# Moving the z projection of a two-pass state-space scan from the first pass to the second, with more buffers for the decay factors

## The chip, the cores and the metric

The kernel runs on all 8 cores of one Trainium2 chip, each core with one sequence of a batch of 8. The metric is the device time in microseconds (us) of the slowest core. Each core has a matrix engine (TensorE, PE in the profile; PEld is its weight load), a vector engine (VectorE, DVE), an activation engine (ScalarE, ACT), GpSimd (POOL) and SyncE (SP), which in this part of the kernel only issues DMA transfers.

## The reference, cut to what matters

Two layers, each an attention-like block and a feed-forward block. The change touches only the attention-like block of layer 1, a bidirectional Mamba layer. Per sequence (2048 tokens here) and per direction (m1 forward, m2 on the reversed sequence):

```
xz = h @ Win;  x, z = split(xz)                  # 1024 channels each
x  = silu(causal_conv4(x) + bconv)
dbc = x @ Wx                                     # 32 for dt, 16 for B, 16 for C
dt = softplus(dbc[..., :32] @ Wdt + bdt)
dA = exp(dt * A)                                 # 16 states per channel
h_t = dA_t * h_{t-1} + dt * B * x                # scan over the tokens
y  = sum over n of C_t * h_t
y  = (y + Dp * x) * silu(z)
out = y @ Wout                                   # 512 columns per direction
```

## The kernel before

Channels lie on partitions: 1024 channels are KT = 8 tiles of 128, called dt 0 to 7, and 2048 tokens are NQ = 4 chunks of QC = 512. `emit_dir` runs twice (two directions), each with 4 chunks in order, so there are 8 chunks of work, one after the other. There is no planner: every engine has its own in-order list of instructions, and the order is the order in which the closures are handed to `b.t` (PE), `b.v` (DVE), `b.s` (ACT), `b.g` (POOL) and `b.y` (SP). A semaphore per engine (sT, sV, sS) counts finished operations; a wait without a number waits for everything handed to that engine so far.

A chunk has these stages:

- Stage 1 (`_s1_t`, `_s1_v`, `_s1_s`), for each dt: PE multiplies h by a tile of Win in a group of 8 matmuls (L200, out of WINS); DVE does the convolution into the one tile XCC (L1428 to L1441); ACT does Silu into XS_CH (L1448); PE adds the tile's part of dbc (L1408). In PE's list the order is group(dt), L1408(dt), group(dt+1), and L1408(dt) waits for the Silu of dt. DVE waits before it writes XCC for dt until the Silu of dt-1 has read it.
- Pass 0 and pass 1 (`npass`), each with 8 of the 16 states. Each begins with 16 matmuls (L1567) that replicate B and C over the partitions, which ACT (L1579) and DVE (L1588) copy to BREP and CREP.
- Then 8 blocks, one for each dt. A block has 8 steps ni. In a step ACT makes the decay factor DAP = Exp(DT_CH * A), and DVE does four things: product U_CH * BREP (L1690), scan (L1694), carry (L1699), product with CREP (L1701). PE adds the result into PSU[dt % 2] by an identity matmul (L1659). DAP has two tiles, so the Exp of step ni waits for the scan of step ni-2. Exp of steps 0 and 1 is `_da01` (L1623), of steps 2 to 7 `_da27` (L1635).
- Pass 0 alone: `emit_softplus(dt + 2)` (L1487 to L1493, three ACT operations) stands in ACT's list between `_da01` and `_da27`; DVE's `emit_dtphv(dt + 1)` (L1502 to L1510) ahead of the block. At the head of the block PE makes the z tile in a group of 8 matmuls (L200, out of WINZ) into PSU[4 + dt % 2]. After `_da27` ACT does Silu of it into its eighth of ZSB (L1674), then `_yev_s` copies the block's sum to YSB (L1709), and after that comes `_da01` of the next block.
- Pass 1 alone: at a block's end DVE does three gate operations (`_g_v`: L1727, L1732, L1735), the last of which multiplies by ZSB; then PE does four matmuls with WOUTS (`_wo_t`, L1745), which accumulate into PSU[4] to PSU[7] over all dt. The first L1690 of the next block overwrites DBXP[0], which these four read, so it waits for them (`tb_cap`); it also waits for its own Exp.
- An epilogue with Gelu (L1757 to L1772).

WOUTS is a part of the same memory as WINZ. WINZ is loaded from pass 0's start on: `_zw0` for dt 0 and 1, `_zwn` for dt+2 once the z group of dt is done.

The first instruction of ACT in nearly each closure has an ACT_TABLE_LOAD ahead of it, listed under the closure's line.

Of the kernel before, what the change touches and what calls it, by code (L numbers as in the profile page):

```python
# [6 lines left out]
F32 = mybir.dt.float32  # L7
# [7 lines left out]
KT = D // 128  # L15
# [66 lines left out]
def hbm_ap(w, offset, dims):  # L82
    return bass.AP(w.tensor if hasattr(w, "tensor") else w, offset, dims)


def build_program(dbg=None):
# [35 lines left out]
    with est:  # L122
# [15 lines left out]
        with nc.Block() as block:  # L138
# [34 lines left out]
            def ydma(g, out, in_):  # L173
                sm = ysems[yrot[0] % 4]
                yrot[0] += 1
                sm.wait(g, sm.n)
                g.dma_start(out=out, in_=in_).then_inc(sm.h, 16)
                sm.n += 16
                return (sm, sm.n)
# [1162 lines left out]
            WOUTS = [WINZB[:, 0:512], WINZB[:, 512:1024]]  # L1342
# [5 lines left out]
            XCC = p3b.enter_context(nc.sbuf_tensor("XCC", [128, QC], F32))  # L1348
            BSTG_B = SROW[0:1, 0:2048].bitcast(BF16)
# [3 lines left out]
            DAP = [p3b.enter_context(nc.sbuf_tensor(f"DAP{i}", [128, QC], BF16)) for i in range(2)]  # L1353
# [4 lines left out]
            ZSB = p3b.enter_context(nc.sbuf_tensor("ZSB", [128, KT * QC], BF16))  # L1358
            SCR4 = p3b.enter_context(nc.sbuf_tensor("SCR4", [128, QC], F32))

            def emit_dir(dr, tg):
# [12 lines left out]
                for ch in range(NQ):  # L1374
# [43 lines left out]
                    def _s1_v(v, ch=ch, dr=dr, st_tm=st_tm, st_vm=st_vm, c0=c0):  # L1418
                        for dt in range(KT):
                            b.sT.wait(v, st_tm[dt])  # L1420
                            if dt == 0:
                                b.sV.wait(v)
                                b.sS.wait(v)
                            if dt >= 1:
                                b.sS.wait(v, sb6 + dt)
                            ps = PSU[dt % 2]
                            wc = lambda k: WCV[:, dt * 4 + k: dt * 4 + k + 1]
                            b.sV.inc(v.tensor_scalar(XCC[:], ps[:, :], wc(3), None, ALU.mult))  # L1428
                            for k in range(3):
                                sh = 3 - k  # L1430
                                b.sV.wait(v)
                                b.sV.inc(v.scalar_tensor_tensor(XCC[:, sh:QC], ps[:, 0:QC - sh],  # L1432
                                                                wc(k), XCC[:, sh:QC],
                                                                ALU.mult, ALU.add))
                                b.sV.wait(v)
                                b.sV.inc(v.scalar_tensor_tensor(XCC[:, 0:sh],
                                                                XZH[:, dt * 3 + k: dt * 3 + k + sh],
                                                                wc(k), XCC[:, 0:sh],
                                                                ALU.mult, ALU.add))
                            b.sV.wait(v)  # L1440
                            b.sV.inc(v.tensor_copy(XZH[:, dt * 3: dt * 3 + 3], ps[:, QC - 3:QC]))  # L1441
                            st_vm[dt] = b.sV.n
                    b.v(_s1_v)

                    def _s1_s(s, ch=ch, dr=dr, st_vm=st_vm):
                        for dt in range(KT):
                            b.sV.wait(s, st_vm[dt])
                            b.sS.inc(s.activation(XS_CH[:, dt * QC:(dt + 1) * QC], XCC[:],  # L1448
                                                  AF.Silu,
                                                  bias=MBC[:, dt: dt + 1]))  # L1450
# [10 lines left out]
                    yev_m, gate_m = {}, {}  # L1461
# [53 lines left out]
                    zw_m, zt_m, zsilu_m = {}, {}, {}  # L1515
                    for npass in range(2):
                        rep_vcap = b.sV.n
                        if npass == 0:
                            emit_dtmm(0)
                            emit_dtmm(1)  # L1520
                            emit_softplus(0)
                            emit_dtphv(0)
                            emit_softplus(1)

                            def _zw0(g, dr=dr):
                                b.sT.wait(g)
                                for j in (0, 1):
                                    zw_m[j] = [ydma(g, WINZ[j][:],
                                                    hbm_ap(WSC[dr], 1048576 + j * 131072,
                                                           [[1024, 128], [128, 8], [1, 128]]))]  # L1530
                            b.y(_zw0)
# [63 lines left out]
                        for dt in range(KT):  # L1595
# [3 lines left out]
                            tb_y = b.sT.n + (1 if npass == 0 else 0)  # L1599
# [5 lines left out]
                            voff = vb_cap + (3 if has_pv else 0)  # L1605
                            for ni in range(8):
                                tts_m[(dt, ni)] = voff + 4 * ni + 2
                                ym_m[(dt, ni)] = voff + 4 * ni + 4
                                ymm_m[(dt, ni)] = tb_y + ni + 1
                                da_m[(dt, ni)] = (sb_cap + ni + 1 if ni < 2  # L1610
                                                  else sb_cap + (3 if has_sp else 0) + ni + 1)

                            def _da01(s, npass=npass, dt=dt, vb_cap=vb_cap):
                                for ni in (0, 1):
                                    n = npass * 8 + ni
                                    pdt = dt - 1 if dt >= 1 else (KT - 1)
                                    prev = tts_m.get((pdt, ni + 6))
                                    w = prev if prev is not None else vb_cap
                                    if npass == 0 and dt == 0:
                                        w = max(w, dtv2_m[0])  # L1620
                                    b.sV.wait(s, w)
                                    acol = ACOL[:, dt * 16 + n: dt * 16 + n + 1]
                                    b.sS.inc(s.activation(DAP[ni % 2][:],  # L1623
                                                          DT_CH[:, dt * QC:(dt + 1) * QC],
                                                          AF.Exp, scale=acol))
                            b.s(_da01)
# [3 lines left out]
                            def _da27(s, npass=npass, dt=dt):  # L1630
                                for ni in range(2, 8):
                                    n = npass * 8 + ni
                                    b.sV.wait(s, tts_m[(dt, ni - 2)])
                                    acol = ACOL[:, dt * 16 + n: dt * 16 + n + 1]
                                    b.sS.inc(s.activation(DAP[ni % 2][:],  # L1635
                                                          DT_CH[:, dt * QC:(dt + 1) * QC],
                                                          AF.Exp, scale=acol))
                            b.s(_da27)

                            def _blk_t(t, npass=npass, dt=dt, c0=c0, vb_cap=vb_cap):  # L1640
                                if npass == 0:
                                    wait_marks(t, zw_m[dt])
                                    if dt >= 2:
                                        b.sS.wait(t, zsilu_m[dt - 2])
                                    else:
                                        b.sV.wait(t, vb_cap)
                                    b.sT.inc(mm_group(t, PSU[4 + dt % 2][:, :],
                                             [(WINZ[dt % 2][:, kt * 128:(kt + 1) * 128],
                                               mv_h(kt, c0, QC)) for kt in range(KT)]))
                                    zt_m[dt] = b.sT.n  # L1650
# [12 lines left out]
                            if npass == 0 and dt + 2 < KT:  # L1663
# [7 lines left out]
                            if npass == 0:  # L1671
                                def _zsl(s, dt=dt):
                                    b.sT.wait(s, zt_m[dt])
                                    b.sS.inc(s.activation(ZSB[:, dt * QC:(dt + 1) * QC],  # L1674
                                                          PSU[4 + dt % 2][:, :], AF.Silu))
                                    zsilu_m[dt] = b.sS.n
                                b.s(_zsl)
# [4 lines left out]
                            def _blk_v(v, npass=npass, dt=dt, tb_cap=tb_cap, rp_sb=rp_sb):  # L1682
                                for ni in range(8):
# [10 lines left out]
                                    b.sV.inc(v.tensor_tensor_scan(HBF[ni % 2][:], DAP[ni % 2][:],  # L1694
# [18 lines left out]
                            else:  # L1713
# [8 lines left out]
                                def _g_v(v, dr=dr, dt=dt):  # L1722
# [13 lines left out]
                                                          ZSB[:, dt * QC:(dt + 1) * QC]))  # L1736
# [395 lines left out]
```

How the kernel before makes its waits and increments, by code:

```python
    def inc(self, inst, k=1):  # L29
        inst.then_inc(self.h, k)
        self.n += k
        return inst
# [1 line left out]
    def wait(self, eng, target=None):  # L34
        eng.wait_ge(self.h, self.n if target is None else target)
# [113 lines left out]
                def _tap(y):  # L149
                    b.wait_all(y, snap)
                    for ap in ap_list:
                        npart = ap.shape[0]
                        nfree = int(np.prod(ap.shape[1:]))
                        y.dma_start(out=hbm_ap(h, state["off"], [[nfree, npart], [1, nfree]]),
                                    in_=ap).then_inc(b.dX.h, 16)
                        b.dX.n += 16
                        state["off"] += npart * nfree
# [3 lines left out]
                def _(g):  # L161
                    if pre is not None:
                        b.wait_all(g, pre)
                    g.dma_start(out=dst_ap, in_=src_ap,
                                allow_slow_non_contiguous=slow).then_inc(b.dW.h, 16)
                    b.dW.n += 16
# [6 lines left out]
            def ydma(g, out, in_):  # L173
                sm = ysems[yrot[0] % 4]
                yrot[0] += 1
                sm.wait(g, sm.n)
                g.dma_start(out=out, in_=in_).then_inc(sm.h, 16)
                sm.n += 16
                return (sm, sm.n)
# [65 lines left out]
            def _p0_y(y):  # L245
                y.dma_start(out=EYEF[:], in_=eye_f[:]).then_inc(b.dX.h, 16)
                y.dma_start(out=EYEB[:], in_=eye_b[:]).then_inc(b.dX.h, 16)
                b.dX.n += 32
                for half in range(2):
```

## Time and profile before

| | before |
|---|---|
| median of 3 runs, us | 9622.71 (9620.59 to 9628.74) |
| the profiled execution's own time, us | 9662.46 |
| its span (core 5, the slowest), us | 9660.9 |
| spans of the 8 cores, us | 9605.2 to 9660.9 |
| busy: PE, DVE, ACT, share of the span | 47%, 50%, 33% |
| chain that ended last, largest shares | DVE 37%, PE 32%, ACT 14%, issue 13% |

The span is from the first to the last instruction of a core; 1.6 us lie around it. "Idle before" is the time in which an engine sat idle ahead of an instruction, with the instruction whose end ended it. In a timeline each line is a start, a duration (of all the instructions merged into the line, with their count), the engine, the line of the program and the tiles; in brackets stands the idle time before it and what ended it. The steps of the two passes of all chunks run from about 4850 to 8970 us.

### The profile page before, as it was taken

The numbers are of one execution on the slowest core, as the hardware profiler recorded it, in microseconds if no ns is written. First come the engines' busy times: TensorE is split into PE (matmuls) and PEld (weight loads), VectorE is DVE, ScalarE is ACT, GpSimd is POOL, SyncE is SP. The second block draws the span as 40 slices with busy tenths as digits, with TensorE's granted clock in tenths as the row PEclk, the third lists the DMA queues.
The fourth block names the chain that finished last, engine by engine and source line by source line (L and its number), as shares of the span: only waits on it lengthen the run. The fifth ranks groups of instructions, "written<-read, shape, count | busy, mean of one in ns | idle before, by whom it ended". The sixth has DMA issues, their size and how long they took to land.

```text
span 9660.9 us, 59720 instructions; the slowest of 8 cores (9605.2 to 9660.9 us)
## 1 busy us (share of the span) xinstructions
PE 4511.1 (47%) x12160; PEld 1377.2 (14%) x12160; DVE 4806.5 (50%) x8041; ACT 3207.5 (33%) x4457; POOL 171.8 (2%) x221
## 2 busy tenths in 40 slices
PE   3645565455547598995232323233332323232334
PEld 1211111111112133331000000000000000000112
DVE  2343343334333322224476675757576766757445
ACT  3333323332332221113252534434252525344321
POOL 0000000000000000000000000000000000000000
PEclk8766666676666687666555555555555555555556
DMA  1033572100000133110000000000000000000010
GB/s 44 8 34 29 62 82 24 18 0 4 4 0 6 30 120 108 44 52 0 12 7 11 11 7 16 4 17 5 16 7 15 7 11 11 7 16 4 25 12 35
DMA packets 203016, 223.08 MB, mean 23 GB/s; under 512 B 131441, under 2 KB 140049, under 8 KB 200561
## 3 DMA queue, kind: packets, MB, share of 16 engines
q0 software_dynamic: 141104, 76.50, 7.4%
q1 hardware_dynamic: 61570, 142.76, 4.6%
q8 instruction: 125, 2.05, 0.1%
q14 instruction: 217, 1.78, 0.1%
HBM read 278.07 MB, written 65.03 MB: 36 GB/s over the span
## 4 chain that ended last, share of the span: by engine, by line
DVE 37%; PE 32%; ACT 14%; issue 13%; DMA 2%; DVEq 1%; POOL 0%; ACTq 0%; SPq 0%; POOLq 0%
DVE HBF L1694 12%; PE P2U L200 10%; PE PSU L200 6%; DVE DBXP L1690 4%; PE PSU L848 3%; PE PSU L857 3%; PE P3U L200 3%; DVE SROW L817 2%; DVE XCC L1432 2%; DVE SCBW L876 1%; PE P3U L1745 1%; DVEq L35 1%; DVE CARRY L1699 1%; ACT SCBW L886 1%; ACT L1623 1%
## 5 line engine op out<-in xcount | busy, mean ns | idle before, releaser
L1659 PE MATMUL P3U<-DBXP,EYEB 128*128 128x512 bf16 x1024 | 592.1, 578 | 2003.3 <-DVE DBXP L1701 2003.3
L1694 DVE TENSOR_TENSOR_SCAN HBF<-DAP,CARRY,DBXP 128x512 bf16<-128x512 bf16 x1024 | 1314.5, 1284 | 110.4 <-DVE DBXP L1690 5.1
L1635 ACT ACTIVATE DAP<-DT_CH,ACOL 128x512 bf16<-128x512 bf16 x768 | 549.6, 721 | 842.0 <-DVE HBF L1694 834.8
L876 DVE CAST SCBW<-PSU 128x512 bf16<-128x512 f32 x512 | 354.1, 692 | 772.6 <-PE PSU L848 768.4
L1690 DVE TENSOR_TENSOR DBXP<-U_CH,BREP 128x512 bf16<-128x512 bf16 x1024 | 429.6, 420 | 379.8 <-PE P3U L1745 120.2
L857 PE MATMUL PSU<-SCBW,HV 128*64 128x512 bf16 x960 | 464.4, 484 | 152.7 <-DVE SCBW L876 118.1
L848 PE MATMUL PSU<-QCB,RCB 128*128 128x512 bf16 x1024 | 476.5, 475 | 66.5 <-DVE ATTO L894 53.3
L886 ACT CAST SCBW<-PSU 128x512 bf16<-128x512 f32 x512 | 300.1, 586 | 568.8 <-PE PSU L848 566.3
L200 PE MATMUL P2U<-YLN,W1E 128*128 128x256 bf16 x1024 | 465.8, 631 | 18.9 <-DMA W2E<-wfsc 18.9
L1659 PEld LDWEIGHTS P3U<-DBXP,EYEB 128*128 128x128 bf16 x1024 | 106.7, 104 | 2528.1 <-issue 2528.1
L1701 DVE TENSOR_TENSOR DBXP<-HBF,CREP 128x512 bf16<-128x512 bf16 x1024 | 424.7, 415 | 3.0 <-issue 3.0
L200 PE MATMUL PSU<-ZLN,WHD 128*128 128x512 bf16 x768 | 200.2, 420 | 264.1 <-DVE RCB L732 116.9
L1150 DVE TENSOR_SCALAR SCR<-P2U,B2C 128x256 f32<-128x256 f32 x128 | 61.9, 484 | 521.7 <-PE P2U L200 510.7
L1635 ACT ACT_TABLE_LOAD x128 | 164.2, 1283 | 428.7 <-DVE HBF L1694 427.8
L200 PE MATMUL P3U<-HLN,WINS 128*128 128x512 bf16 x512 | 224.2, 618 | 171.9 <-DVE X L1772 122.7
L200 PE MATMUL PSU<-SROW,ONESF 1*128 1x512 f32 x128 | 119.9, 1088 | 306.7 <-DVE SROW L817 300.3
L200 PE MATMUL P3U<-HLN,WINZ 128*128 128x512 bf16 x512 | 220.8, 610 | 4.1 <-DVE CREP L1588 4.1
L1428 DVE TENSOR_SCALAR XCC<-P3U,WCV 128x512 f32<-128x512 f32 x64 | 48.1, 751 | 336.3 <-PE P3U L200 336.3
L1408 PE MATMUL P3U<-XS_CH,WXB 128*64 128x512 bf16 x64 | 38.7, 605 | 376.9 <-ACT XS_CH L1448 376.9
L1448 ACT ACTIVATE XS_CH<-XCC,MBC 128x512 bf16<-128x512 f32 x64 | 46.2, 722 | 506.5 <-DVE XZH L1441 506.4
L1699 DVE COPY CARRY<-HBF 128x1 bf16<-128x1 bf16 x1024 | 160.2, 156 | 108.4 <-DVE HBF L1694 3.2
L817 DVE RECIPROCAL SROW<-SROW 1x2048 f32<-1x2048 f32 x16 | 207.1, 12941 | 1.7
(324 smaller groups left out, 7468.7 us busy)
## 6 DMA issues: line engine op xcount, KB each, us to landing
wfsc<-L_ffn_w POOLq DMA_DIRECT2D x16, 2048.0 KB, 90.4
SW1H<-wfsc SPq DMA_DIRECT2D x64, 256.0 KB, 2.6
SW3H<-wfsc SPq DMA_DIRECT2D x64, 256.0 KB, 2.8
SW2C<-wfsc SPq DMA_DIRECT2D x32, 512.0 KB, 3.2
W1E<-wfsc SPq DMA_DIRECT2D x8, 2048.0 KB, 7.8
W2E<-wfsc SPq DMA_DIRECT2D x8, 2048.0 KB, 12.3
WINS<-wmsc SPq DMA_DIRECT2D x64, 256.0 KB, 2.6
WINZ<-wmsc SPq DMA_DIRECT2D x64, 256.0 KB, 2.6
```

The costliest lines, as they stand in the source:

```text
L200: inst = t.matmul(psum_ap, st, mv, start=(i == 0), stop=(i == n - 1))
L817: b.sV.inc(v.reciprocal(ROW_A, ROW_B))
L848: b.sT.inc(t.matmul(PSU[kt % 2][:, :], rcb[:, kt * 128:(kt + 1) * 128], qcb[:, qc * QC:(qc + 1) * QC], start=True, stop=True))
L857: b.sT.inc(t.matmul(PSU[2][0:64, :], HV[:, k2 * 128 + 64 * hh: k2 * 128 + 64 * hh + 64], SCBW[k2 % 2][:], start=(k2 == 0), stop=False))
L876: b.sV.inc(v.tensor_copy(SCBW[kt % 2][:], PSU[kt % 2][:, :]))
L886: b.sS.inc(s.copy(SCBW[kt % 2][:], PSU[kt % 2][:, :]))
L1635: b.sS.inc(s.activation(DAP[ni % 2][:], DT_CH[:, dt * QC:(dt + 1) * QC], AF.Exp, scale=acol))
L1659: b.sT.inc(t.matmul(ybank[:, :], EYEB[:], DBXP[ni % 2][:], start=(ni == 0), stop=(ni == 7)))
L1690: b.sV.inc(v.tensor_mul(DBXP[ni % 2][:], U_CH[:, dt * QC:(dt + 1) * QC], BREP[:, ni * QC:(ni + 1) * QC]))
L1694: b.sV.inc(v.tensor_tensor_scan(HBF[ni % 2][:], DAP[ni % 2][:], DBXP[ni % 2][:], CARRY[:, dt * 16 + n: dt * 16 + n + 1], ALU.mult, ALU.add))
L1699: b.sV.inc(v.tensor_copy(CARRY[:, dt * 16 + n: dt * 16 + n + 1], HBF[ni % 2][:, QC - 1:QC]))
L1701: b.sV.inc(v.tensor_mul(DBXP[ni % 2][:], HBF[ni % 2][:], CREP[:, ni * QC:(ni + 1) * QC]))
```

## The change

- The z group, its Silu and the WINZ loads move from pass 0 to pass 1. In pass 1 the z group of block dt stands in PE's list after `_wo_t` of dt-1 and ahead of the block's L1659; it writes PSU[2 + dt % 2].
- The Silu (`_zsl`) now stands in ACT's list at the head of the block, ahead of its Exps, and writes one of two tiles ZT in place of the 8-tile ZSB. It waits for its z group.
- DAP has four tiles in place of two: `_da03` makes steps 0 to 3 ahead of the softplus, `_da47` steps 4 to 7 behind it; each waits for the scan four steps earlier.
- XCC has a second tile XCC2 in stage 1; DVE waits for the Silu of dt-2 and not of dt-1.
- WOUTS has memory of its own.

```diff
-            WOUTS = [WINZB[:, 0:512], WINZB[:, 512:1024]]
+            WOUTS = [p3b.enter_context(nc.sbuf_tensor(f"WOUTS{i}", [128, 512], BF16)) for i in range(2)]
+            ZT = [p3b.enter_context(nc.sbuf_tensor(f"ZT{i}", [128, QC], BF16)) for i in range(2)]
+            XCC2 = p3b.enter_context(nc.sbuf_tensor("XCC2", [128, QC], F32))
-            DAP = [p3b.enter_context(nc.sbuf_tensor(f"DAP{i}", [128, QC], BF16)) for i in range(2)]
+            DAP = [p3b.enter_context(nc.sbuf_tensor(f"DAP{i}", [128, QC], BF16)) for i in range(4)]
-            ZSB = p3b.enter_context(nc.sbuf_tensor("ZSB", [128, KT * QC], BF16))
...
+                            XC = XCC if dt % 2 == 0 else XCC2
-                            if dt >= 1:
-                                b.sS.wait(v, sb6 + dt)
+                            if dt >= 2:
+                                b.sS.wait(v, sb6 + dt - 1)
...
+                            if npass == 1:
+                                def _zsl(s, dt=dt, vb_cap=vb_cap):
+                                    b.sT.wait(s, zt_m[dt])
+                                    if dt >= 2:
+                                        b.sV.wait(s, gate3_m[dt - 2])
+                                    else:
+                                        b.sV.wait(s, vb_cap)
+                                    b.sS.inc(s.activation(ZT[dt % 2][:],
+                                                          PSU[2 + dt % 2][:, :], AF.Silu))
+                                    zsl_m[dt] = b.sS.n
+                                b.s(_zsl)
+
+                            def _da03(s, npass=npass, dt=dt, vb_cap=vb_cap):
+                                for ni in range(4):
...
-                                    prev = tts_m.get((pdt, ni + 6))
+                                    prev = tts_m.get((pdt, ni + 4))
...
-                            b.s(_da01)
+                            b.s(_da03)
                             if has_sp:
                                 emit_softplus(dt + 2)
-                            def _da27(s, npass=npass, dt=dt):
-                                for ni in range(2, 8):
+                            def _da47(s, npass=npass, dt=dt):
+                                for ni in range(4, 8):
...
                             def _blk_t(t, npass=npass, dt=dt, c0=c0, vb_cap=vb_cap):
-                                if npass == 0:
+                                if npass == 1:
                                     wait_marks(t, zw_m[dt])
                                     if dt >= 2:
-                                        b.sS.wait(t, zsilu_m[dt - 2])
+                                        b.sS.wait(t, zsl_m[dt - 2])
                                     else:
-                                        b.sV.wait(t, vb_cap)
-                                    b.sT.inc(mm_group(t, PSU[4 + dt % 2][:, :],
+                                        b.sV.wait(t, dtv1_m[6 + dt])
+                                        b.sS.wait(t, abs_m[6 + dt])
+                                    b.sT.inc(mm_group(t, PSU[2 + dt % 2][:, :],
...
-                            if npass == 0 and dt + 2 < KT:
+                            if npass == 1 and dt + 2 < KT:
                                 def _zwn(g, dt=dt, dr=dr):
...
-                            if npass == 0:
-                                def _zsl(s, dt=dt):
-                                    b.sT.wait(s, zt_m[dt])
-                                    b.sS.inc(s.activation(ZSB[:, dt * QC:(dt + 1) * QC],
-                                                          PSU[4 + dt % 2][:, :], AF.Silu))
-                                    zsilu_m[dt] = b.sS.n
-                                b.s(_zsl)
...
-                                                          ZSB[:, dt * QC:(dt + 1) * QC]))
+                                                          ZT[dt % 2][:]))
+                                    gate3_m[dt] = b.sV.n
```

## Rows read from the trace of the kernel before

**Rows 1.** The page's part 5: the group with the most DVE time.
```profile
L1694 DVE TENSOR_TENSOR_SCAN HBF<-DAP,CARRY,DBXP 128x512 bf16<-128x512 bf16 x1024 | 1314.5, 1284 | 110.4 <-DVE DBXP L1690 5.1
```

**Rows 2.** Windows: us; PE, PEld, DVE, ACT, POOL busy; PEclk; DMA share; GB/s.
```profile
5271.00:5350.00 79.00, 31.56 (x71) 9.14 (x71) 30.54 (x64) 6.89 (x9) 0.00 (x0) 0.61 0.07 20
5376.00:5571.00 195.00, 65.29 (x133) 15.46 (x131) 148.26 (x277) 113.03 (x134) 0.45 (x1) 0.55 0.03 8
5588.00:5800.00 212.00, 52.36 (x96) 10.12 (x96) 162.99 (x296) 71.97 (x86) 0.00 (x0) 0.50 0.02 8
```

**Rows 3.** Line L1690: what ended DVE's idle time before it (us, times).
```profile
  PE P3U L1745: 120.2, 56
  ACT DAP L1623: 119.7, 48
  PE P3U L200: 70.0, 24
  ACT DAP L1635: 68.6, 48
```

**Rows 4.** Timeline, pass 0: the end of block 6 and head of block 7.
```profile
5547.42 0.58 PE L1659 MATMUL P3U<-DBXP,EYEB 128*128 128x512 bf16 x1 [1.72 <-DVE DBXP L1701]
5547.80 3.24 PE L200 MATMUL P3U<-HLN,WINZ 128*128 128x512 bf16 x8
5548.09 1.28 ACT L1709 ACT_TABLE_LOAD   x1 [3.62 <-PE P3U L1659]
5549.38 0.59 ACT L1709 CAST YSB<-P3U 128x512 bf16<-128x512 f32 x1
5549.98 1.28 ACT L1623 ACT_TABLE_LOAD   x1
5551.28 1.34 ACT L1623 ACTIVATE DAP<-DT_CH,ACOL 128x512 bf16<-128x512 bf16 x2
5552.17 0.42 DVE L1690 TENSOR_TENSOR DBXP<-U_CH,BREP 128x512 bf16<-128x512 bf16 x1 [4.90 <-ACT DAP L1623]
```

**Rows 5.** Timeline, pass 0: block 5, between its steps 1 and 2.
```profile
5503.32 0.42 DVE L1690 TENSOR_TENSOR DBXP<-U_CH,BREP 128x512 bf16<-128x512 bf16 x1 [2.91 <-ACT DAP L1623]
5503.78 1.28 ACT L1487 ACT_TABLE_LOAD   x1
5507.31 1.28 ACT L1635 ACT_TABLE_LOAD   x1
5508.61 1.34 ACT L1635 ACTIVATE DAP<-DT_CH,ACOL 128x512 bf16<-128x512 bf16 x2
5509.50 0.42 DVE L1690 TENSOR_TENSOR DBXP<-U_CH,BREP 128x512 bf16<-128x512 bf16 x1 [1.47 <-ACT DAP L1635]
```

**Rows 6.** Timeline, pass 1: the end of block 0 and head of block 1.
```profile
5609.23 0.69 DVE L1735 TENSOR_TENSOR DBXP<-SCR,ZSB 128x512 bf16<-128x512 f32 x1
5610.20 1.87 PE L1745 MATMUL P3U<-DBXP,WINZ 128*128 128x512 bf16 x4 [2.73 <-DVE DBXP L1735]
5612.17 0.42 DVE L1690 TENSOR_TENSOR DBXP<-U_CH,BREP 128x512 bf16<-128x512 bf16 x1 [2.25 <-PE P3U L1745]
```

**Rows 7.** Timeline, the start of pass 1: last replicating matmul, first product.
```profile
5585.48 0.58 PE L1567 MATMUL P3U<-SROW,ONEROW 1*128 1x512 bf16 x1 [0.59 <-DVE CREP L1588]
5587.83 0.42 DVE L1690 TENSOR_TENSOR DBXP<-U_CH,BREP 128x512 bf16<-128x512 bf16 x1 [0.91 <-ACT DAP L1623]
```

**Rows 8.** Timeline, stage 1: one group, then the turn to the next tile.
```profile
5292.25 3.01 PE L200 MATMUL P3U<-HLN,WINS 128*128 128x512 bf16 x8
...
5300.08 0.72 ACT L1448 ACTIVATE XS_CH<-XCC,MBC 128x512 bf16<-128x512 f32 x1 [8.51 <-DVE XZH L1441]
5300.94 0.61 PE L1408 MATMUL P3U<-XS_CH,WXB 128*64 128x512 bf16 x1 [5.69 <-ACT XS_CH L1448]
5301.48 3.51 PE L200 MATMUL P3U<-HLN,WINS 128*128 128x512 bf16 x8
5305.17 0.75 DVE L1428 TENSOR_SCALAR XCC<-P3U,WCV 128x512 f32<-128x512 f32 x1 [5.18 <-PE P3U L200]
```

**Rows 9.** Tile ZSB: the Silu that moves (ns min/median/max, first and last start).
```profile
L1674 ACT ACTIVATE ZSB<-P3U x64: 597/597/599, 4866.1 to 8756.7; 128x512 bf16<-128x512 f32 x64
```

More of the change, by code:

```diff
@@ L1423, in _s1_v @@
                                 b.sS.wait(v)
-                            if dt >= 1:
-                                b.sS.wait(v, sb6 + dt)
+                            if dt >= 2:
+                                b.sS.wait(v, sb6 + dt - 1)
                             ps = PSU[dt % 2]
                             wc = lambda k: WCV[:, dt * 4 + k: dt * 4 + k + 1]
-                            b.sV.inc(v.tensor_scalar(XCC[:], ps[:, :], wc(3), None, ALU.mult))
+                            b.sV.inc(v.tensor_scalar(XC[:], ps[:, :], wc(3), None, ALU.mult))
                             for k in range(3):
@@ L1431, in _s1_v @@
                                 b.sV.wait(v)
-                                b.sV.inc(v.scalar_tensor_tensor(XCC[:, sh:QC], ps[:, 0:QC - sh],
-                                                                wc(k), XCC[:, sh:QC],
+                                b.sV.inc(v.scalar_tensor_tensor(XC[:, sh:QC], ps[:, 0:QC - sh],
+                                                                wc(k), XC[:, sh:QC],
                                                                 ALU.mult, ALU.add))
                                 b.sV.wait(v)
-                                b.sV.inc(v.scalar_tensor_tensor(XCC[:, 0:sh],
+                                b.sV.inc(v.scalar_tensor_tensor(XC[:, 0:sh],
                                                                 XZH[:, dt * 3 + k: dt * 3 + k + sh],
-                                                                wc(k), XCC[:, 0:sh],
+                                                                wc(k), XC[:, 0:sh],
                                                                 ALU.mult, ALU.add))
@@ L1447, in _s1_s @@
                             b.sV.wait(s, st_vm[dt])
-                            b.sS.inc(s.activation(XS_CH[:, dt * QC:(dt + 1) * QC], XCC[:],
+                            b.sS.inc(s.activation(XS_CH[:, dt * QC:(dt + 1) * QC],
+                                                  (XCC if dt % 2 == 0 else XCC2)[:],
                                                   AF.Silu,
@@ L1460, in emit_dir @@
                     da_m, tts_m, ym_m, ymm_m = {}, {}, {}, {}
-                    yev_m, gate_m = {}, {}
+                    yev_m, gate_m, gate3_m = {}, {}, {}
                     def emit_dtmm(j):
@@ L1513, in emit_dtphv @@
                         b.v(_v)
-                    zw_m, zt_m, zsilu_m = {}, {}, {}
+                    zw_m, zt_m, zsl_m = {}, {}, {}
                     for npass in range(2):
                         rep_vcap = b.sV.n
-                        if npass == 0:
[L1519 to L1523, printed above, removed]
+                        if npass == 1:
                             def _zw0(g, dr=dr):
@@ L1531, in emit_dir @@
                             b.y(_zw0)
+                        if npass == 0:
+                            emit_dtmm(0)
+                            emit_dtmm(1)
+                            emit_softplus(0)
+                            emit_dtphv(0)
+                            emit_softplus(1)
                         rp_gm = {}
@@ L1598, in emit_dir @@
                                 emit_dtmm(dt + 2)
-                            tb_y = b.sT.n + (1 if npass == 0 else 0)
+                            tb_y = b.sT.n + (1 if npass == 1 else 0)
                             has_sp = (npass == 0 and dt + 2 < KT)
@@ L1605, in emit_dir @@
                             voff = vb_cap + (3 if has_pv else 0)
+                            soff = 1 if npass == 1 else 0
+                            if npass == 1:
+                                zt_m[dt] = tb_cap + 1
                             for ni in range(8):
@@ L1609, in emit_dir @@
                                 ymm_m[(dt, ni)] = tb_y + ni + 1
[L1610 to L1614, printed above, removed]
+                                da_m[(dt, ni)] = (sb_cap + soff + ni + 1 if ni < 4
+                                                  else sb_cap + soff +
+                                                  (3 if has_sp else 0) + ni + 1)
+                            if npass == 1:
+                                def _zsl(s, dt=dt, vb_cap=vb_cap):
[10 more added lines that the diff above has]
+                                for ni in range(4):
                                     n = npass * 8 + ni
                                     pdt = dt - 1 if dt >= 1 else (KT - 1)
-                                    prev = tts_m.get((pdt, ni + 6))
+                                    prev = tts_m.get((pdt, ni + 4))
                                     w = prev if prev is not None else vb_cap
@@ L1622, in _da01 @@
                                     acol = ACOL[:, dt * 16 + n: dt * 16 + n + 1]
-                                    b.sS.inc(s.activation(DAP[ni % 2][:],
+                                    b.sS.inc(s.activation(DAP[ni % 4][:],
                                                           DT_CH[:, dt * QC:(dt + 1) * QC],
                                                           AF.Exp, scale=acol))
-                            b.s(_da01)
+                            b.s(_da03)
                             if has_sp:
@@ L1628, in emit_dir @@
                                 emit_softplus(dt + 2)
-                            def _da27(s, npass=npass, dt=dt):
-                                for ni in range(2, 8):
+                            def _da47(s, npass=npass, dt=dt):
+                                for ni in range(4, 8):
                                     n = npass * 8 + ni
-                                    b.sV.wait(s, tts_m[(dt, ni - 2)])
+                                    b.sV.wait(s, tts_m[(dt, ni - 4)])
                                     acol = ACOL[:, dt * 16 + n: dt * 16 + n + 1]
-                                    b.sS.inc(s.activation(DAP[ni % 2][:],
+                                    b.sS.inc(s.activation(DAP[ni % 4][:],
@@ L1636, in _da27 @@
                                                           DT_CH[:, dt * QC:(dt + 1) * QC],
                                                           AF.Exp, scale=acol))
-                            b.s(_da27)
+                            b.s(_da47)
                             def _blk_t(t, npass=npass, dt=dt, c0=c0, vb_cap=vb_cap):
-                                if npass == 0:
+                                if npass == 1:
                                     wait_marks(t, zw_m[dt])
                                     if dt >= 2:
-                                        b.sS.wait(t, zsilu_m[dt - 2])
+                                        b.sS.wait(t, zsl_m[dt - 2])
@@ L1645, in _blk_t @@
                                     else:
-                                        b.sV.wait(t, vb_cap)
-                                    b.sT.inc(mm_group(t, PSU[4 + dt % 2][:, :],
+                                        b.sV.wait(t, dtv1_m[6 + dt])
+                                        b.sS.wait(t, abs_m[6 + dt])
+                                    b.sT.inc(mm_group(t, PSU[2 + dt % 2][:, :],
                                              [(WINZ[dt % 2][:, kt * 128:(kt + 1) * 128],
                                                mv_h(kt, c0, QC)) for kt in range(KT)]))
-                                    zt_m[dt] = b.sT.n
+                                    assert zt_m[dt] == b.sT.n
@@ L1670, in emit_dir @@
                                 b.y(_zwn)
-                            if npass == 0:
-                                def _zsl(s, dt=dt):
-                                    b.sT.wait(s, zt_m[dt])
-                                    b.sS.inc(s.activation(ZSB[:, dt * QC:(dt + 1) * QC],
-                                                          PSU[4 + dt % 2][:, :], AF.Silu))
-                                    zsilu_m[dt] = b.sS.n
-                                b.s(_zsl)
                             if has_pv:
@@ L1693, in _blk_v @@
                                     b.sV.wait(v)
-                                    b.sV.inc(v.tensor_tensor_scan(HBF[ni % 2][:], DAP[ni % 2][:],
+                                    b.sV.inc(v.tensor_tensor_scan(HBF[ni % 2][:], DAP[ni % 4][:],
                                                                   DBXP[ni % 2][:],
```

## The prediction

> **What bounds the kernel now.** I read first the page's list of costliest groups. The scan is its largest DVE group, 1024 of 1284 ns [rows 1], and all 1024 lie in the stretch that the change touches. Then windows of one stage each: DVE is busy 148 of 195 us in a pass 0 and 163 of 212 us in a pass 1, ACT 113 and 72, PE 65 and 52 [rows 2]. No other engine is near full, so DVE sets the pace inside a block, and what is left to win or lose is DVE's idle time between its steps. Third, the line whose waits hold that idle time, L1690, the first product of each step. It has four causes [rows 3]: 56 waits of 120.2 us for the output matmuls (pass 1, one at each turn from a block to the next: 7 turns by 8 chunks, 2.15 us each); 48 of 119.7 us and 24 of 70.0 us for the first Exp of a block (the 24 are labelled PE L200, but stand at the same places; the turns of pass 0 and the pass starts, 72 in all); and 48 of 68.6 us for the Exp of step 2 (6 blocks of pass 0 by 8 chunks, 1.43 us each). Last the timelines of one place of each kind.
>
> At a turn of pass 0 [rows 4] the chain is: PE's last identity matmul ends at 5548.00; ACT loads a table at 5548.09 and copies YSB, loads again at 5549.98, starts the Exp at 5551.28; DVE's product starts at 5552.17. So from PE's end to the load are 0.09 us, and from the start of that load to DVE's product 4.08 us (load, an operation of 0.59, load, Exp until the product can start 0.89 after the Exp's start). The table load comes after the wait: ACT was idle 3.62 us until PE was done and only then loaded. The z group ran at 5547.80 beside all this, and nobody on this chain waited for it.
>
> At a turn of pass 1 [rows 6] the gate ends at 5609.92, four output matmuls run from 5610.20 to 5612.07, and DVE's product follows at 5612.17. The first Exps are long done there, since nothing holds them but a scan of the block before.
>
> **The change part by part.**
>
> *z group and Silu in pass 1, dt 1 to 7 (56 places).* PE's list is in order: output matmuls of dt-1, then the z group of dt. The output matmuls wait for the gate, so the z group can't start before 5612.07 in the example. ACT's list is in order too: the Silu waits for the z group, and all Exps of the block are behind it. DVE's first product waits for the first Exp. What was beside other work is now one chain: z group, table load, Silu, table load, Exp, product.
> - z group: 8 matmuls. From first start to last end a group of 8 takes 3.24 us in pass 0, and 3.51 or, at best, 3.01 us in stage 1 [rows 4, 8]. Behind the output matmuls the pipeline is full, so I count from end to end: at 1.2 GHz a matmul adds about 0.43 us (four take 1.87, which is one of 0.58 and three of 0.43 [rows 6, 4]), 3.4 us for 8, plus 0.1 for the waits between the two, as 3.5. The granted clock is 0.50 in pass 1, the lower level, and 0.61 in stage 1, where the short group beside the usual one is 0.5 us less [rows 2, 8]. The burst is longer now (12 matmuls), so some of that should come here: I take 0.2 off, 3.3 us.
> - From z's end to the product: 0.09 + 4.08 us by the pass 0 chain, whose middle operation of 0.59 has the length of the Silu, 0.597 [rows 4, 9]. Before, PE's end to the product took 0.10 [rows 6]. Added: 4.07.
> - Sum 7.4 us, by 56: **+414 us**.
>
> *The same at dt 0 of pass 1 (8 places).* The z group follows the last replicating matmul, which ends at 5586.06. Then 3.5 us (no long burst ahead) and 4.17 us give 5593.7; before it was 5587.83 [rows 7]. Added 5.9 us, by 8: **+47 us**. The weights of z are no part of it: their load may start at pass 0's last matmul, and the 16 replicating matmuls cover it; later loads have a whole block.
>
> *Four DAP tiles.* In pass 0 the softplus stands between the second and the third Exp: its load starts at 5503.78, the next Exp at 5508.61, and DVE, which started the block at 5503.32, needs it after two steps and waits 1.47 us [rows 5]. With four Exps ahead, ACT is busy with two more (1.34 us) and is back for the fifth at about 5509.95; DVE needs it after four steps, each of at least a product and a scan (0.42 + 1.28) and the product with CREP, as long as the first (0.42), so not before 5511.8. The stall goes: **−69 us** [rows 3]. What becomes late next: nothing within the block, since two Exps take less than one step. In pass 1 the two tiles held up nothing (no waits for L1635 outside those 48), so four give nothing.
>
> *Work that leaves pass 0.* The z group and Silu with its load: the Silu ended before PE's last matmul of the block (ACT idle 3.62 us after it [rows 4]), so both were hidden: 0. The turn itself keeps its two table loads, since each closure of ACT begins with one.
>
> *XCC2.* DVE waits at L1428 for PE alone, 5.18 us. PE's list has L1408(dt) ahead of group(dt+1), and L1408 waits for the Silu: Silu, L1408, group, DVE in series [rows 8]. When the group is done, the Silu has been done for over 4 us. The wait that is removed never ended last: 0. If PE's order did let the next group go ahead, the Silu would be worth 0.72 us by 56, 40 us; the row excludes it.
>
> *WOUTS and the loads.* Same bytes, same waits. A z load is issued when the z group ends and an output weight load a block later, so they do not meet: 0. To be felt, a z load would have to be late by nearly a whole block.
>
> **Sum:** 414 + 47 − 69 = +392 us. On the profiled execution's own time, 9662.5 (span 9660.9 and 1.6 around it), that is 10054. The median of the runs is 39.8 us under this execution; the added time is the same in each, so the median becomes 9622.7 + 392 = **10015 us**, slower by 4.1%.
>
> On the dearest part of that chain the rows are plain: a table load of 1.28 us, and the operation behind it starts within 0.02 us of its end, twice at this turn [rows 4]. A page of the Trainium skill says otherwise: ScalarE: Activation LUTs, section What ACT_TABLE_LOAD costs, gives 1283 ns for the load, as the trace does, plus about 1380 ns of drain for each switch. As an estimate by this page, two switches at 64 places would add 2 × 1.38 × 64 = 177 us to the sum; the sum goes by the rows.
>
> **The rivals.**
>
> *A. The z work stays hidden, and the DAP gain is all that shows (faster).* Mechanism: DVE's first product does not wait for the z group itself (its PE wait is for the output matmuls), so if the first Exps ran before the Silu, the z chain would have the whole block as cover. Time: 9622.7 − 69 = 9554. The point from which it decides is the place of one instruction in ACT's list. Against it: the list has the Silu first, and the trace shows ACT taking its list in order and idling at the copy of YSB with Exps ready behind it [rows 4]. 3 in 100.
>
> *B. TensorE at 2.4 GHz.* Output matmuls and z group make one burst of over 5 us. If the clock rose early in all, a matmul would add 0.21 and the group 1.7 us: 64 × 1.7 = 109 less than cold, so against my sum (which took off 11 already) about 98 less: 9917. For it: 0.61 in stage 1, and 0.55 where pass 0 has z groups [rows 2]. Against it: stage 1 has bursts of 4.1 us (L1408 and a group), and still 3.51 is a group's usual length [rows 8]. 7 in 100.
>
> *C. The Silu's table load runs ahead of its wait.* It would hide 1.28 us behind the z group: 64 × 1.28 = 82 less, 9933. Against it, the load behind the wait at the copy of YSB [rows 4]. 4 in 100.
>
> *D. A switch to Silu and back costs more than its load.* Place: the two loads at each of 64 turns; it decides once ACT shows a gap behind a load that is not in rows 4. If each gap were as long as the load, 2 × 1.28 × 64 = 164 us more: 10179. Against it, the gaps of 0.02 us [rows 4]. 2 in 100. The drain of the page named above is such a gap.
>
> *E. The softplus stall stays, or a new one of its size comes at step 4.* Then +461, 10084. The count above leaves ACT nearly 2 us. 6 in 100.
>
> **How the numbers follow.** My forecast has 78 in 100, and its own range is 9975 to 10050 (the z group between 3.0 and 3.6 us, 38 us over 64 places, and about 20 us for how runs differ). The range that should hold 8 in 10 reaches a little towards B and E: 9955 to 10065. About 0.2%, some 19 us, is what a measurement of this kernel can tell from no change. Slower by more: 0.96 (the forecast, B to E, all but A and what I do not foresee). Faster: 0.03. Same: 0.01.
>
> **What would show it.** In pass 1, L1690 waits at each turn for an Exp of the new line of `_da03`, not for the output matmuls, for about 9.5 us in place of 2.15, 56 times; at pass 1's start about 6.8. A block of pass 1 is longer by 7.4 us. The 48 waits for the second Exp closure are gone. Stage 1 is unchanged to 1 us a chunk. The Silu's table load starts right behind the z group's end, never before. Turns of pass 0 keep their 4.9 us at block 7. I am wrong if the waits at the turns of pass 1 stay short, if a z group takes under 2.5 us, or if something in pass 0 depends on the z group in a way that the rows do not show.

## The result, and the profile after

| | before | after |
|---|---|---|
| median of 8 runs each, us | 9625.37 (9620.14 to 9632.48) | 9989.14 (9974.83 to 10016.89) |
| ratio to before | 1 | 1.0382, 95% interval 1.0367 to 1.0396 |
| the profiled execution, time and span, us | 9662.46, 9660.9 | 10016.89, 10015.4 |

The kernel became 3.8% slower, 364 us by the medians (353 to 381 by the interval); 392 us had been forecast, with 9955 to 10065 us as the range. A second, later set of runs (x10 below) gave 1.0377 (1.0341 to 1.0413). The profiled execution of each kernel is 28 to 37 us above its median.

The line that the forecast rests on, L1690, is L1705 in the changed kernel. What ended DVE's idle time before it:

```profile
L1705 DVE TENSOR_TENSOR DBXP<-U_CH,BREP x1024: 417/418/427, 4847.7 to 9316.1; 128x512 bf16<-128x512 bf16 x171
its engine sat idle before it (us, times) until:
  ACT DAP L1644: 738.5, 128
```

Against [rows 3] the three other causes are gone and one is left: the first Exp of a block, at all 128 block heads. The idle time went from 378.5 us (the four rows) to 738.5, by 360 us, and the spans differ by 354.5. That is the whole loss, at one line. The 128 waits, summed by kind from their timeline rows, are 56 turns of pass 1 with 503.5 us (8.99 each, from 8.70 to 9.76), 8 starts of pass 1 with 54.0 (6.75 each), and 64 heads of pass 0 with 181.0 (0.28 at block 0, mostly 2.91, and 4.90 at block 7, as [rows 4, 5]).

One turn of pass 1, the timeline (start, duration, engine, line):

```profile
6409.65 0.69 DVE L1750 TENSOR_TENSOR DBXP<-SCR,ZT 128x512 bf16<-128x512 f32 x1
6410.49 1.87 PE L1761 MATMUL P3U<-DBXP,WOUTS 128*128 128x512 bf16 x4 [2.59 <-DVE DBXP L1750]
6412.15 2.66 PE L200 MATMUL P3U<-HLN,WINZ 128*128 128x512 bf16 x8
6414.94 1.28 ACT L1629 ACT_TABLE_LOAD   x1 [17.15 <-PE P3U L200]
6416.24 0.60 ACT L1629 ACTIVATE ZT<-P3U 128x512 bf16<-128x512 f32 x1
6416.85 1.28 ACT L1644 ACT_TABLE_LOAD   x1
6418.15 1.95 ACT L1644 ACTIVATE DAP<-DT_CH,ACOL 128x512 bf16<-128x512 bf16 x3
6419.04 0.43 DVE L1705 TENSOR_TENSOR DBXP<-U_CH,BREP 128x512 bf16<-128x512 bf16 x1 [8.70 <-ACT DAP L1644]
```

Read it downwards against [rows 6]: there the product followed the output matmuls by 0.10 us; here five lines stand between them. ACT had been idle for 17.15 us before the Silu's table load. It had nothing to do in the second half of the block before, and the next four Exps stood behind the Silu; their tiles came free one by one as scans of that block ended, the last at 6406.57, over 8 us before the load. ACT's idle time costs nothing by itself. What the order costs is DVE's wait of 8.70 us.

The same place at its slowest:

```profile
5076.81 1.86 PE L1761 MATMUL P3U<-DBXP,WOUTS 128*128 128x512 bf16 x4 [2.70 <-DVE DBXP L1750]
5078.48 3.62 PE L200 MATMUL P3U<-HLN,WINZ 128*128 128x512 bf16 x8
5082.23 1.28 ACT L1629 ACT_TABLE_LOAD   x1 [17.87 <-PE P3U L200]
...
5086.33 0.42 DVE L1705 TENSOR_TENSOR DBXP<-U_CH,BREP 128x512 bf16<-128x512 bf16 x1 [9.76 <-ACT DAP L1644]
```

From the Silu's load to the product it is 4.10 us in both. Only the z group differs: from the end of the output matmuls to its own end it adds 2.45 us in the first and 3.43 in the second. The granted clock over these two stretches (the same columns as [rows 2]) is 0.73 and 0.50:

```profile
6412.36:6414.81 2.45, 2.45 (x8) 0.75 (x6) 0.00 (x0) 0.00 (x0) 0.00 (x0) 0.73 0.00 0
5078.67:5082.10 3.43, 3.42 (x9) 0.88 (x6) 0.00 (x0) 0.00 (x0) 0.00 (x0) 0.50 0.00 0
```

So in the slow turn TensorE stayed at its lower level to the end of the group, and in the fast one it rose to the upper level on the way.

### The profile page after: what moved, and what is told of

Read it like the earlier page. It is cut to its first block, busy times and chain, and to the rows that moved or that the text cites. A ratio compares the mean times of both kernels' runs of the same rounds, so it can differ in the third digit from the quotient of the medians.

```text
span 10015.4 us, 59792 instructions; the slowest of 8 cores (9955.8 to 10015.4 us)
## 1 busy us (share of the span) xinstructions
PE 4480.0 (45%) x12160; PEld 1376.4 (14%) x12160; DVE 4802.5 (48%) x8041; ACT 3167.0 (32%) x4457; POOL 171.8 (2%) x221
## 4 chain that ended last, share of the span: by engine, by line
DVE 37%; PE 32%; issue 13%; ACT 13%; DMA 2%; DVEq 1%; POOL 0%; ACTq 0%; SPq 0%; POOLq 0%
DVE HBF L1709 13%; PE P2U L200 9%; PE PSU L200 6%; PE P3U L200 4%; DVE DBXP L1705 4%; PE PSU L848 3%; PE PSU L857 3%; DVE SROW L817 2%; ACT L1644 2%; DVE XCC L1434 1%; DVE SCBW L876 1%; DVEq L35 1%; PE P3U L1761 1%; DVE CARRY L1714 1%; ACT DAP L1644 1%
## 5 line engine op out<-in xcount | busy, mean ns | idle before, releaser
L1705 DVE TENSOR_TENSOR DBXP<-U_CH,BREP 128x512 bf16<-128x512 bf16 x1024 | 429.4, 419 | 740.3 <-ACT DAP L1644 738.5
L1656 ACT ACTIVATE DAP<-DT_CH,ACOL 128x512 bf16<-128x512 bf16 x512 | 358.9, 719 | 304.4 <-DVE HBF L1709 300.2
L1629 ACT ACT_TABLE_LOAD x64 | 82.1, 1283 | 993.4 <-PE P3U L200 993.4
L1644 ACT ACTIVATE DAP<-DT_CH,ACOL 128x512 bf16<-128x512 bf16 x512 | 327.4, 710 | 1.5
L1724 ACT ACT_TABLE_LOAD x64 | 82.1, 1283 | 633.0 <-PE P3U L1681 633.0
L1430 DVE TENSOR_SCALAR XCC<-P3U,WCV 128x512 f32<-128x512 f32 x64 | 48.1, 751 | 337.0 <-PE P3U L200 337.0
```

Source lines behind the costliest of these rows:

```text
L1644: b.sS.inc(s.activation(DAP[ni % 4][:], DT_CH[:, dt * QC:(dt + 1) * QC], AF.Exp, scale=acol))
L1656: b.sS.inc(s.activation(DAP[ni % 4][:], DT_CH[:, dt * QC:(dt + 1) * QC], AF.Exp, scale=acol))
L1705: b.sV.inc(v.tensor_mul(DBXP[ni % 2][:], U_CH[:, dt * QC:(dt + 1) * QC], BREP[:, ni * QC:(ni + 1) * QC]))
```

## The experiments

All times are medians of 4 runs or more, beside the kernel before on the same chip. "Before" was 9636 to 9640 us on these chips, so ratios are compared, and a difference in us is a difference of ratios times 9638. By the intervals, such a difference is good to some 20 us (25 for x6 against x5, 27 for x2, 36 for x9, 10 for x4).

### One part at a time

**x1_dap4**: four DAP tiles on the kernel before. The two new tiles lie in memory that is idle in the passes.

```diff
+ DAP = [2 tiles as before] + [WINS[1][:, 0:QC], WINS[1][:, QC:2 * QC]]
  # steps 0 to 3 ahead of the softplus, 4 to 7 behind; DAP[ni % 4]; waits four scans back
+ if dt == 1: b.wait_all(g, s1snap)      # load of WINS[1] for the next chunk
```

> Four DAP tiles alone on the kernel before (the two new tiles lie in the second WINS tile, whose load for the next chunk waits for the chunk's end). Theory: the 48 waits of 1.43 us for the Exp of step 2 go and nothing else moves: 69 us less, 9556. Rival: the stall moves to step 4, where the softplus now ends: 9625, and the profile shows DVE waiting for the second Exp closure there.

Measured: ratio 0.9931 (0.9913 to 0.9949), 66 us less. What ended the waits of the same line:

```profile
  PE P3U L1747: 120.1, 56
  ACT DAP L1625: 104.9, 43
  PE P3U L200: 84.7, 29
```

The fourth row of [rows 3] is gone, and the others sum to what they were (the second and third together 189.6 and 189.7). The theory stands: the stall does not come back at step 4.

**x4_xcc2**: the second XCC tile on the kernel before.

```diff
+ XCC2 = BREP[:, 0:2 * QC].bitcast(F32)
  # stage 1 as in the change: XC = XCC or XCC2 by dt % 2, wait for the Silu of dt-2
```

> The second XCC tile alone on the kernel before (it lies in BREP, which is free in stage 1). Theory: PE's order has the Silu on the chain anyway, nothing moves: 9625 within 10. Rival: DVE gains the Silu's time at 56 places, 40 us: 9585.

Measured: ratio 1.0007 (0.9997 to 1.0017); DVE's wait at the head of a tile:

```profile
  PE P3U L200: 336.1, 64
```

It was 336.3 us, 64 times, before. The wait that the edit removes was never the last one.

**x2_zmove_dap2**: the whole change with two DAP tiles.

```diff
- DAP ... for i in range(4)
+ DAP ... for i in range(2)          # _da03/_da47 split at step 2 again
```

> The whole change but with two DAP tiles as before. Theory: the terms add up, so 69 us more than the changed kernel: 9989 + 69 = 10058, of which 433 us over before are the z chain alone (64 places by 6.8). Rival: the deeper DAP also shortens the head of a pass 1 block; then more than 10058.

Measured: ratio 1.0454 (1.0431 to 1.0478), 69 us above the changed kernel's 1.0382 and 438 above before. The line's waits:

```profile
  ACT DAP L1644: 740.8, 128
  ACT DAP L1656: 68.7, 48
```

The parts add up in the times and in the waits. The z chain and the DAP tiles don't touch each other.

### Which part of the z chain costs

**x3_exp_first**: the changed kernel with one closure of ACT moved.

```diff
-                            if npass == 1:  b.s(_zsl)      # ahead of _da03
                             b.s(_da03)
                             ...
                             b.s(_da47)
+                            if npass == 1:  b.s(_zsl)      # behind _da47
```

> The changed kernel with the Silu moved in ACT's list from ahead of the block's Exps to behind them; PE's list and all tiles stay. Theory: the loss is the order of ACT's list alone, so the z chain is hidden in the block and only the DAP gain is left: 9625 - 69 = 9556; the first product of a pass 1 block waits for the output matmuls again, 2.2 us. Rival: the z group between the output matmuls and the identity matmuls costs its own 3.3 us at 56 places: 9741. Rival: table switches cost by themselves wherever they stand: near 9989.

Measured: ratio 0.9923 (0.9907 to 0.9939), 74 us less than before and 442 less than the changed kernel, with the same instructions on every engine. The turn of pass 1:

```profile
5590.76 1.87 PE L1760 MATMUL P3U<-DBXP,WOUTS 128*128 128x512 bf16 x4 [2.59 <-DVE DBXP L1749]
5592.42 2.68 PE L200 MATMUL P3U<-HLN,WINZ 128*128 128x512 bf16 x8
5592.74 0.43 DVE L1704 TENSOR_TENSOR DBXP<-U_CH,BREP 128x512 bf16<-128x512 bf16 x1 [2.12 <-PE P3U L1760]
...
5602.33 1.28 ACT L1655 ACT_TABLE_LOAD   x1
5603.62 0.60 ACT L1655 ACTIVATE ZT<-P3U 128x512 bf16<-128x512 f32 x1
5604.24 1.28 ACT L1632 ACT_TABLE_LOAD   x1
```

The z group runs beside DVE's first product and the scan behind it; the Silu and both loads lie in ACT's free time ten microseconds later. The ratio is within the interval of x1's (0.9931), which has the DAP tiles and not the move. So neither the z group's place in PE's list nor the table switches cost anything by themselves that these runs can tell. It is the place of one instruction in ACT's list, as rival A put it: its 9554 us from 9622.7 are a ratio of 0.9929.

**x7_zcopy_one_load**: the Silu of z is left out. A copy takes its place in the closure of the Exps, and this closure has one table load for both.

```diff
-  b.sS.inc(s.activation(ZT[dt % 2][:], PSU[2 + dt % 2][:, :], AF.Silu))   # own closure
+  b.sS.inc(s.copy(ZT[dt % 2][:], PSU[2 + dt % 2][:, :]))                  # first in _da03
```

> The changed kernel with the Silu of z replaced by a plain copy (left out: the Silu) in the same closure as the Exps, so that the chain at each of 64 places has one table load fewer. Theory: a load costs on this chain what its row shows, 1.28 us: 64 x 1.28 = 82 us less, 9907. Rival: each switch also costs a drain of its own length or more: 9825 or less.

Measured: ratio 1.0285 (1.0269 to 1.0301), 93 us less than the changed kernel.

```profile
5607.12 1.28 ACT L1629 ACT_TABLE_LOAD   x1 [17.58 <-PE P3U L200]
5608.42 0.59 ACT L1629 CAST ZT<-P3U 128x512 bf16<-128x512 f32 x1
5608.90 2.56 ACT L1644 ACTIVATE DAP<-DT_CH,ACOL 128x512 bf16<-128x512 bf16 x4
5609.80 0.42 DVE L1705 TENSOR_TENSOR DBXP<-U_CH,BREP 128x512 bf16<-128x512 bf16 x1 [7.89 <-ACT DAP L1644]
```

From load to product are now 2.68 us where 4.10 had been, 1.42 less, by 64 places 91 us. That is the load of 1.28 and 0.14 more, mostly because without a load between them the Exp starts before the copy has ended (5608.90 against 5609.01). The waits of L1705 in this profile fell by less, from 738.5 to 666.5 us: the z groups in it are longer by 18.7 us in all.

```profile
L200 PE MATMUL P3U<-HLN,WINZ 128*128 128x512 bf16 x512 | 209.2, 582 | 0.0
```

So the near agreement of 93 us by the medians and 91 by the rows is partly luck. All three figures, the waits' 72 too, are far from the 164 us or more that a drain of the load's length per switch would have given. The Trainium skill (ScalarE: Activation LUTs, What ACT_TABLE_LOAD costs) gives about 1380 ns of drain, beside the load, for every switch to a different table set. The load's 1283 ns are in every row here, and behind no load shown is there a gap of over 0.02 us. Whether the tables of Silu and Exp are different sets, no run shows.

### Orders that give something back

**x8_exp_first_late_copy**: x3, and in pass 0 the copy to YSB goes behind the next block's first four Exps too.

```diff
                             b.s(_da03)
+                            if npass == 0 and dt >= 1:
+                                def _yev_l(s, dt=dt - 1):
+                                    b.sT.wait(s, ymm_m[(dt, 7)])
+                                    b.sS.inc(s.copy(YSB[:, dt * QC:(dt + 1) * QC], PSU[dt % 2][:, :]))
```

> The version with the Exps ahead of the Silu, and in pass 0 the copy to YSB put behind the first four Exps of the next block as well. Theory: at the turns of pass 0 DVE waits for a copy and two loads in the same way (6 times 2.9 and once 4.9 us in each of 8 chunks); with the Exps ahead it waits only for PE's last matmul, so about 170 us less than without: 9390. Rival: the copy then delays the softplus, and DVE waits for it at step 4 or at the next block's dt operations: less than half of the gain.

Measured: ratio 0.9732 (0.9714 to 0.9750), 184 us less than x3.

```profile
  PE P3U L1770: 120.4, 56
  ACT DAP L1633: 9.5, 16
  PE P3U L1688: 6.7, 8
```

The waits for the first Exp fell from 188.1 us in x3 to 9.5, and 6.7 us for PE came in. The turns of pass 0 had the same fault as the changed kernel's turns of pass 1, an operation that waits for PE ahead of Exps whose tiles are free.

**x5_after_s1order** and **x6_s1order_one_xcc**: the changed kernel with PE's order in stage 1 turned, with two XCC tiles and with one.

```diff
- group(dt); wait Silu(dt); L1408(dt)            # for each dt
+ group(dt); wait Silu(dt-1); L1408(dt-1)        # the next group goes ahead
```

> The changed kernel with PE's order in stage 1 changed: the group of dt+1 stands ahead of L1408 of dt. Theory: the order was what kept XCC2 idle; stage 1 then runs at DVE's own pace, about 5.1 us a tile in place of 9.8, so 56 x 4.7 = 262 us less than the changed kernel: 9727. Rival: stage 1 is held by something else (the weight loads, PSUM): near 9989.

> The same with one XCC tile. Theory: with the new order the Silu of dt stands between DVE's tiles, about 1 us with its wait, part of which DVE waits for PE anyway: 56 x 0.7 = 38 us more than with two tiles, 9765. Rival: XCC2 is worth nothing in either order: 9727.

Measured: 1.0078 (1.0062 to 1.0093), 293 us less than the changed kernel, and 1.0113 (1.0093 to 1.0134), 34 us more than that. The waits at the head of a tile, first with two tiles, then with one:

```profile
  PE P3U L200: 54.0, 22
```

```profile
  ACT XS_CH L1453: 62.2, 56
  PE P3U L200: 35.4, 8
```

Of the changed kernel's 337.0 us at this line, 283 were PE's order; most of the rest stands at the first and third tile of each chunk. Only with that order turned does XCC2 remove a wait that counts: with one tile DVE waits for the Silu at 56 places, and the waits sum to 43.6 us more.

The gain is 31 us larger than forecast, and DVE's pace accounts for that. The expectation took 5.1 us a tile; a tile without a wait takes 4.56 us, as from the first to the second row here, and 56 × 0.54 is 30 us.

```profile
5261.28 0.75 DVE L1433 TENSOR_SCALAR XCC<-P3U,WCV 128x512 f32<-128x512 f32 x1
5265.84 0.75 DVE L1433 TENSOR_SCALAR XCC<-P3U,WCV 128x512 f32<-128x512 f32 x1
5267.10 3.58 PE L200 MATMUL P3U<-HLN,WINS 128*128 128x512 bf16 x8
5270.85 0.75 DVE L1433 TENSOR_SCALAR XCC<-P3U,WCV 128x512 f32<-128x512 f32 x1 [0.47 <-PE P3U L200]
```

The clock helps to reach that pace. Behind a group of 3.58 us DVE waits 0.47 us, as in the last row, and some groups take only 1.90 us:

```profile
5245.00:5290.00 45.00, 22.77 (x65) 6.97 (x64) 30.48 (x64) 9.91 (x12) 1.00 (x2) 0.73 0.14 36
```

```profile
5256.99 1.90 PE L200 MATMUL P3U<-HLN,WINS 128*128 128x512 bf16 x8
```

TensorE's granted clock is 0.73 in this window, where PE's gaps between groups are shorter, and was 0.61 in [rows 2]. How much longer the tiles would be at the lower level throughout was not measured.

**x9_all**: all three orders. **x10_after_again**: the changed kernel, on the same chip.

> All three orders together: Exps ahead of the Silu, the YSB copy behind the next block's first Exps, and stage 1 with the next group ahead of L1408. Theory: the three savings are of different places and add up. As ratios to before: 0.9732 for the first two, less 1.0382 - 1.0078 = 0.0304 for the third, 0.943, about 9090. Rival: the pieces overlap; above 0.955, 9200.

> The changed kernel itself once more, beside the version above on one chip. Expected: 1.038 of before.

Measured: 0.9444 (0.9406 to 0.9481), 9111 us, and 1.0377 (1.0341 to 1.0413). The savings add up. The best version is 5.6% faster than the kernel before; it has the change's buffers and the same work, with other orders on ACT and PE.

## Why the prediction was right, point by point

**The z chain in pass 1** was the term that decided: 414 us forecast, and by the waits 503.5 − 120.2 = 383. The mechanism holds, x3 removes it with one moved closure. Its second half, 4.07 us added from z's end to the product, was read from a turn of pass 0 and held within 0.06 (0.13 us to the load and 4.10 from there in both turns shown, where 0.09 and 4.08 were forecast; in x7 one load less is 1.42 us less). Its first half was mis-sized: "3.3 us" for the z group, where 8.99 − 2.15 − 4.07 = 2.77 us came out. I had taken 0.2 off for the clock, and it was 0.7. In the shortest turn the group took 2.45 us, under the 2.5 that I had named as a sign of being wrong; the mean is above it. The z group's matmuls say the same, by their mean duration in ns (the second number), before and after:

```profile
L200 PE MATMUL P3U<-HLN,WINZ 128*128 128x512 bf16 x512 | 220.8, 610 | 4.1 <-DVE CREP L1588 4.1
L200 PE MATMUL P3U<-HLN,WINZ 128*128 128x512 bf16 x512 | 190.5, 539 | 0.0
```

At 56 places 0.53 us are 30 us, and 392 − 30 = 362, against 364 measured (353 to 381). So this covers the miss; that it comes so near is partly luck. The four output matmuls and the z group are one unbroken burst. In most turns the clock rises from its lower level (1.2 GHz) to 2.4 GHz in that burst, earlier or later. Over the stretch of the z group its mean is 0.73 in the turn with the shortest wait (8.70 us), 0.67 to 0.68 in those of 8.89, and 0.50 in the two longest (9.76). That is why turns differ by up to 1 us. Rival B, the clock high early in all groups, had the mechanism in part and the size wrong: it needed groups 1.7 us shorter, and they came out 0.7 us shorter on average, 1.05 at most.

**dt 0 of pass 1**: 47 us forecast; 54.0 − 7.3 (8 of 0.91 [rows 7]) = 46.7.

**Four DAP tiles**: −69 us forecast, −66 alone (x1), −69 within the change (x2). Rival E is out.

**Work that leaves pass 0**: 0 forecast. The 64 heads of pass 0 held 182.4 us before (119.7 + 70.0 less 7.3 [rows 3, 7]) and 181.0 after.

**XCC2**: 0 forecast and 0 measured (x4; in the changed kernel the wait at a tile's head is 337.0 us, 336.3 before), for the reason given: PE's order had the Silu on the chain. The 40 us named for the other order came out as 34, give or take 25 (x6 against x5).

**The loads**: the weights of z were never waited for; one kind of load was, WOUTS, with 9.1 us in all against 6.1 before, a few us that the forecast put at nothing.

```profile
L1761 PE MATMUL P3U<-DBXP,WOUTS 128*128 128x512 bf16 x256 | 119.4, 621 | 168.9 <-DVE DBXP L1750 159.7 <-DMA WOUTS<-wmsc 9.1
```

**Rivals C and D**: all 64 of the Silu's loads waited for the z group, and x7 prices a load at about itself. Rival D's 164 us, and the 177 us of the estimate ahead of the rivals, did not come: either would have put the time at over 10150 us, and 9989 was measured.

```profile
L1629 ACT ACT_TABLE_LOAD x64 | 82.1, 1283 | 993.4 <-PE P3U L200 993.4
```

## What to carry to other kernels

On an engine with an in-order list, put the operations that only need free buffers ahead of the one that waits for another engine. Deeper buffers bring nothing at a place where such a wait stands in front of the work that would fill them: the first product of the 128 blocks waited 740.8 us with two DAP tiles (x2) and 738.5 with four, while ACT idled 15.5 us per block of pass 1 ahead of the Silu. What the four tiles gave, they gave inside the blocks of pass 0. Before a second buffer is added, look at which wait ends last: one that never ends last buys nothing by being removed, until the order that hides it is changed too. When work moves to a place where it is not hidden, price its whole chain to the next operation of the engine that sets the pace, with the loads and switches on the way.

## What the runs showed of the hardware that was not expected

- TensorE's clock rose inside a short burst. Of twelve matmuls of 512 columns in one piece, with one matmul of 0.59 us per step of 2.3 us in the block before them, the last eight took 2.45 us at a mean granted clock of 0.73 in one turn and 3.43 us at 0.50 in another. A second profile of the same kernel, taken later (x10), has the same sum of waits at these turns, 503.4 us against 503.5, so the spread repeats with the program. In stage 1 the closer order brought groups of 1.90 us.
- ACT overlaps two operations by 0.11 us where no table load lies between them (x7), so that taking out a load of 1.28 us shortened the chain by 1.42.
